# Four PSUM banks for the rows of head 14, and two tiles of the last head moved from VectorE to ScalarE and GpSimd

### What is the reference?

```python
x = x + _layernorm(_L0_attn_ref(_layernorm(x), ...))     # one head of width 256, then an MLP
...
# second block, of x + _layernorm(_L0_ffn_ref(_layernorm(x), ...))
D_MODEL, N_HEADS, N_EXPERTS, TOP_K, EXPERT_HIDDEN = 256, 16, 8, 2, 128
xn = layer_norm(x, g1, b1)
q, k, v = xn @ Wq, xn @ Wk, xn @ Wv                      # 16 heads of width 16
attn = softmax(q @ k.T / sqrt(16))                       # per head, over 1024 keys
o = (attn @ v) @ Wo
x = x + o
xf = layer_norm(x, g2, b2)
gate = xf @ Wg
cw = weights of the top 2 of 8 experts
h = relu(xf @ W1[e]);  y = h @ W2[e]
return x + sum over e of cw[e] * y[e]
```

### What does the change do?

Head 14's four products get banks 0, 1, 2 and 6, and the waits between them go. Two waits stand before them instead: that the sum in bank 2 has been added to z and that head 14's sums have been read out of bank 6. VectorE now starts on a tile of head 14 when its own product is there, not when all four are. Head 15's products use banks 4, 5, 3 and 0, and wait for the first tile of head 14 to be read. Of head 15's four tiles VectorE scales and adds only 0 and 1; tiles 2 and 3 are scaled by ScalarE into `moe_part` and added to z by GpSimd in one operation, after VectorE has added all of head 14. The first fills go to bank 1 in place of bank 2, once head 14's second tile is read.

```diff
--- before.py
+++ after.py
@@ -281,6 +281,7 @@
         prepared, rows_zeroed = semaphore("buffers_prepared"), semaphore("last_rows_zeroed")
         wo_last_loaded, last_ready = semaphore("wo_last_loaded"), semaphore("last_heads_ready")
         wo_added, last_added = semaphore("wo_added"), semaphore("last_heads_added")
+        last_scaled, last_part_added = semaphore("last_head_scaled"), semaphore("last_head_part_added")
         a_normed, z_done = semaphore("a_normed"), semaphore("z_done")
         part1_done, rest_done = semaphore("part1_done"), semaphore("rest_done")
         part2_done, part3_done = semaphore("part2_done"), semaphore("part3_done")
@@ -334,12 +335,11 @@
         ST, PV, LAG = 4, 6, 3
 
         DIRECT = 2
-        WO_BANK, LAST_BANK = 2, ((0, 1, 0, 1), (4, 5, 6, 3))
+        WO_BANK, LAST_BANK = 2, ((0, 1, 2, 6), (4, 5, 3, 0))
         GATE_BANK, UP_BANK, DOWN_BANK, FINAL_BANK = 6, (7, 0, 1), (2, 4), (7, 0, 1, 4)
 
         def last_out(n, t):
-            column = D * (t // 2) if n == 0 else 0
-            return banks[:, LAST_BANK[n][t], column:column + D]
+            return banks[:, LAST_BANK[n][t], 0:D]
         HEAD0 = 2 * TH + 1
 
         def step_base(j):
@@ -492,10 +492,12 @@
             pool.memset(o_rows[:, :, D - DIRECT * DK:D], 0.0).then_inc(rows_zeroed, 1)
             for j in range(NH):
                 head_values(j)
+            late = slice(TH // 2, TH)
+            pool.wait_ge(last_scaled, 2)
+            pool.wait_ge(last_added, TH)
+            pool.tensor_tensor(z[:, late, :], moe_part[:, 0, :, :], z[:, late, :], ALU.add).then_inc(last_part_added, 1)
             for g in range(len(own_pairs)):
                 ln_m.roots(pool, g)
-            late = slice(TH // 2, TH)
-
             for e in range(NE - 1):
                 pool.wait_ge(part_scaled, 2 * (e + 1))
                 if e > 0:
@@ -669,6 +671,11 @@
                     if (j, kt) in ((NH - 2, 4), (NH - 1, 1)):
                         attention_hi(j - (NH - 2))
             copy_o(NH - 1)
+            act.wait_ge(inv_done, NH)
+            for t in (2, 3):
+                act.wait_ge(last_ready, TH + t + 1)
+                act.activation(moe_part[:, 0, t - 2, :], last_out(1, t), ACT.Copy, scale=inv_sum[:, 1, t:t + 1])\
+                    .then_inc(last_scaled, 1)
 
             for k in range(K):
                 act.wait_ge(xfT_ready, k + 1)
@@ -950,7 +957,7 @@
 
             def last_head_row(n, t):
                 dve.wait_ge(inv_done, NH - DIRECT + n + 1)
-                dve.wait_ge(last_ready, TH if n == 0 else TH + t + 1)
+                dve.wait_ge(last_ready, TH * n + t + 1)
                 dve.wait_ge(*((wo_added, K + t // 2 + 1), (last_added, t + 1))[n])
                 dve.scalar_tensor_tensor(out=z[:, t, :], in0=last_out(n, t),
                                          scalar=inv_sum[:, n, t:t + 1], in1=z[:, t, :], op0=ALU.mult, op1=ALU.add)\
@@ -962,8 +969,11 @@
             divide_head(NH - 1)
             for g, some in enumerate(own_pairs):
                 for t in some:
-                    last_head_row(1, t)
-                    dve.wait_ge(last_added, TH + t + 1)
+                    if t < 2:
+                        last_head_row(1, t)
+                        dve.wait_ge(last_added, TH + t + 1)
+                    else:
+                        dve.wait_ge(last_part_added, 1)
                     ln_m.tile_stats(dve, t, z[:, t, :])
                 ln_m.moments(dve, g)
             for g, some in enumerate(own_pairs):
@@ -1336,9 +1346,10 @@
             def last_head(n):
 
                 pe.wait_ge(wo_last_loaded, 16 * TH)
+                if n == 0:
+                    pe.wait_ge(wo_added, K + 1)
+                    pe.wait_ge(inv_done, NH - 1)
                 for u in range(TH):
-                    if n == 0 and u >= 2:
-                        pe.wait_ge(last_ready, u - 1)
                     pe.matmul(last_out(n, u), o_out[VW * u:VW * u + DK, n, :], wo_last[VW * u:VW * u + DK, n, 0:D],
                               start=True, stop=True).then_inc(last_ready, 1)
 
@@ -1407,10 +1418,11 @@
 
             transpose_head(NH - 1)
             pe.wait_ge(exp_done, NH * T)
-            pe.wait_ge(inv_done, NH - 1)
             pe.wait_ge(wo_added, 2 * K)
+            pe.wait_ge(last_added, 1)
             last_head(1)
-            fill(WO_BANK, FILL_TAIL[0])
+            pe.wait_ge(last_added, 2)
+            fill(LAST_BANK[0][1], FILL_TAIL[0])
             for q in range(TH):
                 if q == 2:
                     fill(WO_BANK, FILL_TAIL[1])
```

### What does the profiler show before the change?

One profiled execution on the slowest core, in us unless ns is written; L12 is line 12 of the kernel. 1 busy time (PEld: TensorE's weight loads), 2 busy tenths in 40 slices (PEclk: granted clock), 3 DMA queues, 4 the chain that ended last, 5 costly groups with the idle time before them and its releaser, 6 DMA issues.

```text
span 330.3 us, 6313 instructions; the slowest of 8 cores (327.6 to 330.3 us)
## 1 busy us (share of the span) xinstructions
PE 308.8 (94%) x2502; PEld 223.2 (68%) x2502; DVE 215.2 (65%) x425; ACT 185.9 (56%) x341; POOL 68.6 (21%) x72
## 2 busy tenths in 40 slices
PE   8979799999999999998999999999999999999980
PEld 4868778989989988977854444444444446578970
DVE  4674835245255784883279888888888873567576
ACT  1537869279468077046204777777677777333440
POOL 2131200910950134143300000000000000010462
PEclk9998979999999999999999999999999999899996
DMA  6930054000001000029740121112111100000001
GB/s 164 261 119 1 13 212 127 2 0 0 2 0 34 0 0 3 1 87 300 210 121 2 39 71 54 39 39 58 52 39 38 38 3 0 2 2 0 0 3 64
DMA packets 15584, 18.16 MB, mean 55 GB/s; under 512 B 1857, under 2 KB 12993, under 8 KB 15554
## 3 DMA queue, kind: packets, MB, share of 16 engines
q1 hardware_dynamic: 15552, 17.75, 18.4%
q10 hardware_dynamic: 2, 0.00, 0.0%
HBM read 12.47 MB, written 5.24 MB: 54 GB/s over the span
## 4 chain that ended last, share of the span: by engine, by line
PE 79%; DVE 11%; ACT 4%; issue 3%; POOL 2%; POOLq 0%; ACTq 0%
PE banks L105 13%; PE banks L106 13%; PE banks L107 13%; PE banks L1324 11%; PE banks L1296 9%; PE banks L1313 8%; PE banks L1230 4%; PE banks L1179 2%; DVE maxima L884 2%; ACT f L519 2%; DVE x_in L99 1%; PE banks L1333 1%; POOL vh L488 1%; PE banks L1185 1%; PE banks L1078 1%
## 5 line engine op out<-in xcount | busy, mean ns | idle before, releaser
L652 ACT ACTIVATE probs<-banks 128x512 f32<-128x512 f32 x128 | 76.0, 598 | 46.3 <-PE banks L1313 42.3
L884 DVE TENSOR_REDUCE maxima<-banks 128x1 f32<-128x1024 f32 x64 | 77.9, 1223 | 21.7 <-PE banks L1296 19.8
L1313 PE MATMUL banks<-q_stack,k_stack 98*128 98x512 bf16 x128 | 48.5, 384 | 0.4 <-ACT probs L652 0.4
L1324 PE MATMUL banks<-probs,vh 128*32 128x128 f32 x1024 | 41.2, 279 | 0.0
L1324 PEld LDWEIGHTS banks<-probs,vh 128*32 128x32 f32 x1024 | 24.1, 109 | 24.7 <-issue 14.3
L1296 PE MATMUL banks<-k_stack,q_stack 96*128 96x512 bf16 x128 | 38.4, 381 | 1.9 <-DVE maxima L884 0.7
L707 DVE TENSOR_TENSOR wide_lo<-f,wide_hi 128x512 fp32r<-128x512 f32 x32 | 24.1, 760 | 22.5 <-ACT wide_hi L512 22.5
L1230 PE MATMUL banks<-wqk_hi 128*128 128x512 f32 x95 | 27.5, 430 | 0.0
L488 POOL COPY vh<-rows_v 128x128 f32<-128x128 f32 x16 | 4.6, 293 | 107.1 <-PE banks L1324 107.1
L519 ACT ACTIVATE f<-banks,columns 128x512 f32<-128x512 f32 x20 | 14.0, 698 | 19.5 <-PE banks L107 15.2
L1313 PEld LDWEIGHTS banks<-q_stack,k_stack 98*128 98x128 bf16 x128 | 13.1, 103 | 17.1 <-issue 8.8
(11 more groups left out here) (215 smaller groups left out, 687.0 us busy)
## 6 DMA issues: line engine op xcount, KB each, us to landing
k_stack<-k_rows SPq DMA_DIRECT2D x16, 192.0 KB, 2.6
k_rows<-k_parts SPq DMA_DIRECT2D x4, 384.0 KB, 3.6
q_stack<-q_rows SPq DMA_DIRECT2D x16, 96.0 KB, 1.9
x_in<-in_x SPq DMA_DIRECT2D x4, 256.0 KB, 5.1
w_raw<-in_W2T SPq DMA_DIRECT2D x1, 1024.0 KB, 9.4
w_raw<-in_W3T SPq DMA_DIRECT2D x1, 1024.0 KB, 12.0
xT_raw<-in_U SPq DMA_DIRECT2D x1, 1024.0 KB, 8.0
qk<-in_U SPq DMA_DIRECT2D x1, 1024.0 KB, 6.6
```

The lines of the kernel that those rows point to most:

```text
L652: act.activation(probs[:, n % (2 * T), :], banks[:, ST + n % 2, :], ACT.Exp).then_inc(exp_done, 1)
L884: dve.tensor_reduce(maxima[:, j % 2, q:q + 1], banks[:, 2 * ((step - 1) % 2):2 * ((step - 1) % 2) + 2, :], AX.XY, ALU.max).then_inc(max_re ...
L1313: pe.matmul(banks[:, ST + n % 2, :], k_stack[0:rows, slot, P * kt:P * kt + P], q_stack[0:rows, slot, :], start=True, stop=True).then_inc(s ...
L1324: mm = pe.matmul(banks[VW * u:VW * u + VW, PV + j % 2, 0:QUARTER], vh[:, j % 2, kt, :], probs[:, (T * j + kt) % (2 * T), QUARTER * u:QUART ...
```

### What were the times without the change?

| | |
|---|---|
| median of the runs | 332.22 us |
| profiled execution | 332.05 us, span 330.3 us |
| spans of the cores | 327.6 to 330.3 us |
| granted TensorE clock, means of the cores | 0.970 to 0.981 |
| busy: PE, PEld, DVE, ACT, POOL | 94%, 68%, 65%, 56%, 21% |
| chain that ended last, by engine | PE 79%, DVE 11%, ACT 4%, issue 3%, POOL 2% |

### What was expected?

The prediction took one chain through TensorE, ScalarE and VectorE beside fourteen fills, with the slowest core setting the time. Head 14's gain, plus head 15's where fills are short, made 332.2 less 0.8 to 1.2: 331.3 us, range 330.6 to 332.1.

### What happened to the run time?

About level: a run takes 0.3% less time than it did.

| | before | after |
|---|---|---|
| median | 332.27 us | 331.63 us |
| undisturbed runs | 331.96 to 332.45 us | 329.12 to 332.02 us |
| ratio, 95% interval | | 0.997, 0.9956 to 0.9984 |
| profiled execution, span of its slowest core | 332.05, 330.3 us | 331.86, 330.1 us |

The change makes the kernel 0.3% faster, 0.6 us.

What follows compares the result with a forecast made beforehand.

Steps and rivals of the forecast that it cites:

- the first term: Head 14's eight instructions, four banks for two: everything after starts at least 0.54 us earlier, up to 0.78.
- Tiles 2 and 3 of head 15 by ScalarE and GpSimd: Head 15: two of VectorE's four rows leave it, it hardly waits, its chain gets some 0.75 us shorter.
- On the slowest core only the first term counts: Core 5: fills take 4.82 us and end just as VectorE is ready, so head 15's shorter VectorE chain gains nothing.
- both terms: Head 14's and head 15's gains together: on core 7, with fills of 3.49 us, both count, about 1.5 us.
- The rest of the program only moves forward: Behind the changed stage: the rest only starts earlier, so 332.2 less 0.8 to 1.2 us gives 331.3 us.
- its way to the other side: Experts' first matmuls: the clock fall moves there, or GpSimd's late sum delays tiles 2 and 3; 333.0 us, no separate chance.

Runs made afterwards that it cites:

- The four banks alone: Changed kernel with head 15's tiles 2 and 3 back on VectorE; stage 10.91 to 10.93 us, one undisturbed run 332.96 us.
- the split alone: Changed kernel with head 14 back in two banks by turns, old waits; stage 10.79 us on core 2, 11.40 to 11.44 on the others.

### Why was the prediction right, and where two of its steps were not?

The main cause of the measured outcome: the change shortens the stretch from head 14's first product to the gate by 1.7 to 2.0 us on every core, and the slowest core gives 1.5 of it back, because TensorE's clock now falls to its lower level in the experts' matmuls there. The slowest core before was 284.09 + 11.91 + 34.30 = 330.3 us, the slowest after 284.28 + 10.02 + 35.80 = 330.1 us (start of head 14, from there to the gate, from the gate to the end; a start 0.2 us later takes the remainder). The granted clock on that core after the change is 1.00 up to the gate and 0.50 from 297.78 to 301.00 us. What shows it: with one fill behind each of the gate's eight products no core has that lower level behind the gate (35.9 to 36.0 us from the gate to the end on every core, in both kernels), and then the late cores of the two kernels, those that reach head 14 some 2 us after the others, stand 1.5 to 2.2 us apart (331.7 to 332.1 us against 329.9 to 330.2), and the profiled executions 334.05 against 332.06 us. A second pair, 331.98 against 332.12 us, does not show it, as the first of these had no late core; the evidence is core by core and not in the whole times.

- **The time.** 331.3 us was forecast, with a range of 330.6 to 332.1; the median is 331.63 us. The number held, but by luck: two errors in it cancel. Nor does its sum follow from its own terms. It takes off 0.8 to 1.2 us, while it grants the slowest core only the first term, 0.54 to 0.78, which would give 331.4 to 331.7 us.
- **Head 14's products in four banks, worth 0.54 to 0.78 us.** Right, at the upper end. They took 0.71 us in place of 1.49. The lower bound of 0.54 came from a row of 0.95 us in which the clock was already falling. With this part of the change alone the stretch took 10.92 us, against 11.70 on cores whose fills had run at the upper level. The Trainium skill, page "PSUM — Partial Sum Buffer", section "PSUM bank collisions raise a hardware error", quotes that different row tiles can't use one bank at a time. Both kernels keep to it, the one before by making the third and fourth product wait for the first and second, so no run here shows what a breach does; the eight instructions took 1.49 us with two banks and these waits, 0.71 with four.
- **Tiles 2 and 3 of head 15 by ScalarE and GpSimd, worth 0.75 us, with hardly a wait.** Right in kind: from 10.92 to 10.02 us it is 0.90. From ScalarE's start to the end of GpSimd's sum it took the 2.2 us that were forecast (287.11 to 289.33 us), and VectorE went on at 289.36.
- **On the slowest core only the first term counts, since its fills take 4.82 us.** This step failed. The duration of the fills was taken as given, but it was TensorE's clock that made it (0.50 from 288 to 290 us, in the fills of the slowest core before), and the change acts on the clock. With head 14 in two banks the lower level lay in the fills on most cores (4.7 to 5.1 us), with four banks on none, and they took 3.49 us everywhere. The four banks alone do that: it was so on eight of eight cores, while with the split alone seven of eight had slow fills. So both terms counted on every core. And even where the fills stayed slow, the split alone was worth 0.3 to 0.6 us and not nothing.
- **The rest of the program only moves forward.** This step failed as well, and by as much. From the gate to the end a core takes 34.2 us or, if the lower level falls in its experts, 35.8. The two late cores profiled before had the short one, ending at 330.0 and 330.3 us (with the long one it would be 331.3 and more, and no undisturbed core of that kernel ended later than at 330.5); the slowest core after has the long one. The forecast named a fall in the experts' first matmuls as its way to the other side, with 333.0 us. The fall came, but it took back only part of the gain.
- **How sharp that is.** The four banks alone shorten the stretch by 0.8 to 1.2 us, and yet their one undisturbed run took 332.96 us, longer than any undisturbed run of the kernel before (331.91 to 332.63): late core, 10.92 and 35.74 us make 331.0 of span.
- **Why the times after spread from 329.1 to 332.0 us** while those before stay within 0.5: with a late core and a long rest it is 331.4 to 332.0 (14 of 19 undisturbed runs), with late cores that all have the short rest 330.5 (3), with no late core 329.1 (2). The first kind is read from a trace, the others from the spans of the cores.

The Trainium skill, page "TensorE: Matmul & The Clock Gate", section "What's actually happening", says that the gate sets the clock by how busy the engine has been recently. The traces here agree in part. The gate's matmuls of 8 columns came before the one fall and head 14's products in two banks, with their waits, before the other, and full matmuls among the gate's ended the fall behind it. But by the profile's own measure TensorE was busy without a break from the gate's first matmul to that fall (3.48 of 3.48 us).

What stays open: why, with the shorter stretch, late cores got the long rest that they hadn't before. It is not that the fall simply moved out of the fills: two cores before, and seven of eight with the split alone, fell in the fills and again behind the gate. Also open is what makes some cores late by 2 us. It comes about in the first 60 us, in both kernels: by then the traces of the late cores hold 275 to 279 matmuls, those of the others 290 to 300. The granted clock is 1.00 on every core from 60 to 280 us and 0.91 to 0.97 before that, but the sum of the lower level does not explain it, as the four cores with 0.91 are the earliest.

### What carries over to other kernels?

A duration that is long because the clock was low is no constant: ask what ran before it, and whether the change touches that. When a stage is cut on every core and the time hardly moves, split each core's span at a fixed instruction behind the stage, and compare the pieces core by core; here that showed 1.9 us of gain and 1.5 us of clock where the medians showed 0.6. And a half of a change can be slower than none while both halves together are faster (332.96, 332.2 and 331.6 us here, the first from one run), if the clock falls at another place: judge a small step by its stretch first and by the slowest core second.

### What did the runs show of the hardware that was not expected?

- Eight products of 16 rows and 256 columns in four banks took 0.71 us, in two banks by turns, with waits between the pairs, 1.49 us, at the same granted clock (1.00 from 284.0 to 286.0 us on core 5 before).
- TensorE counts as busy in every microsecond from the gate on (3.48 of 3.48 us on core 6 after), and still the level fell some 1.3 us behind the gate's last matmul: a full busy share in the profile did not mean here that the clock held. On core 7 before, 1.52 us of waiting behind full fills was followed by no fall for 5 us.
- Eight matmuls of 512 columns among the gate's sixteen of 8 columns cost 1.7 us and ended the fall behind it on 24 of 24 profiled cores; without them it was there on 4 of 8 cores before and on 4 of 8 after, on 7 of 8 with either half of the change alone, and on 1 of 8 with more fills where TensorE waits ahead of the gate.
